# Four layer normalisations per batch move from VectorE to GpSimd in an adaptive-norm attention and mixture-of-experts block

## The chip, the cores and the metric

The kernel runs on one core of a Trainium2 chip (trn2). A core has TensorE (PE) for matrix products, VectorE (DVE), ScalarE (ACT) and GpSimd (POOL) for the rest, and SyncE (SP), which issues most transfers here. Each engine works through its own instruction stream in order, and the engines meet at semaphores. The metric is the time of one execution in microseconds on the device, lower is better. A profiled execution also leaves a trace with every instruction's start and duration.

## What is computed

The input x has 32 batches of 256 rows of 128 values. Each batch has six modulation rows, made from a condition vector (`mod` below); all weights are float32.

```python
h = _layernorm(x) * (1 + ca) + sa                       # norm a
x = x + ga * linear_attention(h)                        # softmaxed q and k, ctx = k^T v, y = q ctx
h = _layernorm(x) * (1 + cb) + sb                       # norm b
x = x + gb * _L0_ffn_ref(h)

def _L0_ffn_ref(x):
    xn = _ln(x, ln1_g, ln1_b)                           # norm c
    attn = softmax(q k^T / sqrt(8))                     # 16 heads of width 8
    x = x + (attn v) @ Wo + bo
    xt = _ln(x, ln2_g, ln2_b)                           # norm d
    expert = argmax(softmax(xt @ gate_w))               # one of 8 experts per row
    moe = gelu(xt @ W1[expert] + b1) @ W2[expert] + b2
    rm = gelu(xt @ rW1 + rb1) @ rW2 + rb2               # shared expert, all rows
    return x + moe * gate * coef0 + rm * coef1
```

So every batch passes four layer normalisations, a to d.

## The kernel before, in words

A batch is two tiles of 128 rows (`TPB` = 2). The first part of the program is a pipeline written out by hand: `drive` runs 39 iterations t, and in iteration t stage s works on batch t - s. The stages are LOAD 0 (load x, norm a), FRONT 1 (linear attention), NORM 2 (norms b and c, q and k), SPREAD 3 (v, and the spreading of q and k over heads by a trip through HBM), MAX 4 (scores for the row maxima), EXP 5 (scores again, exponentials, probabilities times v), BACK 6 (output projection, norm d, gate logits) and ROUTE 7 (slots of the rows in the experts' lists). From iteration 6 to 31 all stages up to BACK are at work.

Each iteration has 16 slots, one per head. On each engine a slot issues the head's own work first (on TensorE `scores` for MAX and `scores_t` for EXP, on VectorE the maximum L1231, on ScalarE the exponential L949), and then the small jobs of the other stages whose slot it is: the tables `JOBS` and `STEPS` give job names and slots. There is no scheduler behind it: the order of the code, slot by slot, is each engine's order. TensorE's scores of slot h wait until the maximum of slot h - 2 has left their bank.

The order of jobs around the change, by slot:

- slot 8 att_out (TensorE), slot 9 stats_d, slot 11 norm_d, slot 13 moe_in_T (TensorE transposes the result of norm d; ScalarE scales it), slot 15 logits
- slot 12 stats_a, slot 14 lin_out (TensorE L721, VectorE L1276, GpSimd L1594 and L1596) and norm_a, slot 0 of the next iteration x_T (TensorE transposes the result of norm a)
- slot 0 stats_b, slot 3 norm_b, slot 6 stats_c, slot 8 norm_c, slot 12 h_T (TensorE transposes the result of norm c)

A normalisation has three steps: VectorE takes mean and variance (`moments`, L1153 and L1156), GpSimd makes the inverse deviation (`rstd`, L1495 and L1497, the latter a power of -0.5), and VectorE subtracts the mean and multiplies (`normalise`, L1162), one instruction of 128x128 per tile. In slot 9 GpSimd goes on after `rstd` with two operations on res (L1620 and L1623). In iterations 11 to 34 GpSimd also issues two indirect DMAs, the scatters of `scatter_tile` (L1585), in slots 4 and 10, that send kept rows to their experts' lists.

The rows after norm d are needed twice: at once for the gate logits, and later by the scatters and the shared expert. The kernel before has small tiles `xm` (rows) and `xmT` (transposed), and GpSimd copies them into the long arrays `keep` (L1626, slot 11) and `moe_in_T` (L1629, slot 14); the semaphore `kept` counts those copies.

After the pipeline come the shared expert's first groups, the experts' tiles (71 of them in a loop) and the output; the change does not touch them but for one wait on `kept`.

Of the kernel before, what the change touches and what calls it, by code (L numbers as in the profile page):

```python
# [33 lines left out]
P = 128  # L34
# [121 lines left out]
def adaln_block(nc, x_d, c_d, wmod_d, wqkv_lin_d, wo_lin_d, bo_lin_d, vec_d, wqkv_d, bqk_d, bv_d, wo_d, bo_d,  # L156
                wlog_d, blog_d, w1_d, b1_d, w2_d, b2_d, out_d):
    with ExitStack() as ctx:
# [112 lines left out]
        x3 = take([TPB, D])  # L271
        xm = take([TPB, D])
        xmT = take([S])
        rows_in = xm[0:NVEC, 0, :]
        mod_ga = take([1, D])
# [47 lines left out]
        def sems(names):  # L323
# [10 lines left out]
         k_max_ready, recips, y_scaled, x1_ready, h_scaled, h2_ready, qk_split, split_stored, qk_spread, oT_ready,  # L334
         o_rec_ready, h2b_ready, x3_scaled, res_ready, kept) = sems(
             "x_loaded ga_loaded modb_loaded gb_loaded max_full max_done exp_full exp_done pv_done q_max_ready "
             "k_max_ready recips y_scaled x1_ready h_scaled h2_ready qk_split split_stored qk_spread oT_ready "
             "o_rec_ready h2b_ready x3_scaled res_ready kept")
        stats_a, stats_b, stats_c, stats_d = (sem(f"stats_{x}") for x in "abcd")
# [124 lines left out]
        def vec(n):  # L464
            return vecs_T[:, n:n + 1]
# [136 lines left out]
        def _(pe):  # L602
# [143 lines left out]
            def back(t, slot):  # L746
# [16 lines left out]
                if slot == SLOT["moe_in_T"]:  # L763
                    pe.wait_ge(norm_d, 2 * b + 2)
                    transpose_tiles(t, "moe_in_T", [xm[:, n, :] for n in range(TPB)])
                if slot == SLOT["logits"]:
                    w = open_bank(t, "logits")
                    taken(pe, t, "moe_in_T")
                    for n in range(TPB):
                        last = pe.matmul(w[:, n * NL:(n + 1) * NL], xmT[:, n * P:(n + 1) * P], w_log[:],  # L770
                                         start=True, stop=True)
                    close_bank("logits", last)
# [16 lines left out]
            def shared_up(g, cs):  # L789

                for c in cs:
                    if g == 0 and c == 0:
                        pe.wait_ge(exp_done, B * HEADS)
                        pe.wait_ge(shared_loaded, 16 * len(SHARED_WEIGHTS))
                    if g == 0 and c == 0:
                        pe.wait_ge(kept, 2 * FILL * GB)
                    if g * FC + c >= 2:
                        pe.wait_ge(gelu_done, g * FC + c - 1)
                    pe.matmul(up_bank(g, c)[:], w_shared[:, c * P:(c + 1) * P], group_cols(g), start=True, stop=True  # L799
                              ).then_inc(up_full, 1)  # L800
# [106 lines left out]
        def _(act):  # L907
# [131 lines left out]
            def back(t, slot):  # L1039
                b = t - BACK  # L1040
                if slot == SLOT["ctx_T"]:
                    full(act, t, "ctx_T")
                    free(act.activation(o_T[:], bank_of("ctx_T")[:, 0:S], ACT.Copy), "ctx_T")
                if slot == SLOT["moe_in_T"]:
                    full(act, t, "moe_in_T")
                    wait(act, kept, 2 * b)
                    free(act.activation(xmT[:], bank_of("moe_in_T")[:, 0:S], ACT.Identity, bias=vec(LN2B),
                                        scale=vec(LN2G)), "moe_in_T")
# [52 lines left out]
        def _(dve):  # L1101
# [55 lines left out]

            def normalise(dst, src, mv, rs, b, rstd, norm):

                dve.wait_ge(rstd, 2 * b + 2)  # L1160
                for n in range(TPB):
                    dve.tensor_scalar(dst[:, n:n + 1, :], src(n), mv[:, n, 0:1], rs[:, n:n + 1], ALU.subtract, ALU.mult  # L1162
                                      ).then_inc(norm, 1)

            def route_wait(g, op):
# [53 lines left out]
            def iteration(t, r):  # L1219
# [4 lines left out]
                for slot in range(HEADS):  # L1224
# [17 lines left out]
                    if active(t, LOAD) and slot == SLOT["stats_a"]:  # L1242
                        wait_apart(dve, x_loaded, 16 * (t - LOAD) + 16)
                        moments(lambda n: tile(res, t, n), st_a, mv_a, t, stats_a, mean_a)
                    if active(t, LOAD) and slot == SLOT["norm_a"]:
                        if active(t, FRONT):
                            full(dve, t, "x_T")
                        normalise(xn, lambda n: tile(res, t, n), mv_a, rs_a, t, rstd_a, norm_a)
                    if t - 1 in ROUTE_AT:
# [30 lines left out]
            def norm(t, slot):  # L1280
                b = t - NORM
                if slot == SLOT["stats_b"]:
                    wait_apart(dve, x1_ready, b + 1)
                    moments(lambda n: tile(res, b, n), st_b, mv_b, b, stats_b, mean_b)
                if slot == SLOT["norm_b"]:
                    normalise(h_norm, lambda n: tile(res, b, n), mv_b, rs_b, b, rstd_b, norm_b)
                if slot == SLOT["stats_c"]:
                    wait_apart(dve, h2_ready, b + 1)
                    moments(lambda n: tile(keep, b, n), st_c, mv_c, b, stats_c, mean_c)
                if slot == SLOT["norm_c"]:  # L1290
                    normalise(xc, lambda n: tile(keep, b, n), mv_c, rs_c, b, rstd_c, norm_c)

# [11 lines left out]
            def back(t, slot):  # L1304
# [16 lines left out]
                if slot == SLOT["stats_d"]:  # L1321
                    taken(dve, t, "att_out")
                    moments(lambda n: x3[:, n:n + 1, :], st_d, mv_d, b, stats_d, mean_d)
                if slot == SLOT["norm_d"]:
                    wait(dve, kept, 2 * b)
                    normalise(xm, lambda n: x3[:, n:n + 1, :], mv_d, rs_d, b, rstd_d, norm_d)
                if slot == SLOT["logits"]:
# [148 lines left out]
        def _(pool):  # L1476
# [15 lines left out]
            def rstd(mv, rs, b, mean, ready):  # L1492
# [4 lines left out]
                pool.tensor_tensor(rs[:], rs[:], half_neg[:], ALU.pow).then_inc(ready, 1)  # L1497

            def split_max(b, half):

# [9 lines left out]
            def iteration(t, r):  # L1510
# [5 lines left out]
                if t == BACK:  # L1516
                    pool.wait_ge(slots_stored, 16)
                    pool.memset(before[:, 0, 0, :], 0.0).then_inc(before_ready, 1)
# [19 lines left out]
                for slot in range(HEADS):  # L1538
# [19 lines left out]
                    if active(t, LOAD) and slot == SLOT["stats_a"]:  # L1558
                        rstd(mv_a, rs_a, t, mean_a, rstd_a)
                    if t in ROUTE_AT and slot == PRE["count"]:  # L1560
                        count_before(ROUTE_AT[t])
# [17 lines left out]
            def scatter_tile(g, i):  # L1579

                first, n = ROUTED[g]
                if i == 0:
                    pool.wait_ge(route_step, ROUTE_OPS * (g + 1))
                    pool.wait_ge(kept, 2 * (first + n))
                pool.indirect_dma_start(  # L1585
# [12 lines left out]
            def norm(t, slot):  # L1598
                b = t - NORM
                if slot == SLOT["stats_b"]:  # L1600
                    rstd(mv_b, rs_b, b, mean_b, rstd_b)
                if slot == SLOT["norm_b"]:
                    wait_apart(pool, norm_b, 2 * b + 2)
                    wait_apart(pool, modb_loaded, 16 * b + 16)
# [4 lines left out]
                if slot == SLOT["stats_c"]:  # L1609
                    rstd(mv_c, rs_c, b, mean_c, rstd_c)  # L1610

            def back(t, slot):
# [11 lines left out]
                if slot == SLOT["norm_d"]:  # L1624
                    wait_apart(pool, norm_d, 2 * b + 2)
                    pool.tensor_copy(batch(keep, b), xm[:]).then_inc(kept, 1)  # L1626
                if slot == SLOT["keep_T"]:
                    taken(pool, t, "moe_in_T", wait_apart)
                    pool.tensor_copy(moe_in_T[:, bass.ds(b * S, S)], xmT[:]).then_inc(kept, 1)  # L1629

# [73 lines left out]
```

## Time and profile before

| | |
|---|---|
| median of 3 runs | 1099.7 us (1097.02 to 1099.82) |
| profiled execution | 1098.6 us, span of its trace 1096.8 us |
| TensorE's mean granted clock in it | 0.936 |
| instructions | 25488 |
| busy: TensorE, VectorE, ScalarE, GpSimd | 962.4, 813.8, 667.7, 614.5 us |

The span runs from the first to the last recorded instruction; the execution's own time has a little around it. Busy time of TensorE is modelled from the instructions' ends. The granted clock is a share of TensorE's full clock of 2.4 GHz; 0.50 is its lower level, 1.2 GHz. Spans on GpSimd are rough. The pipeline fills about the first 810 us.

### The profile page before, as it was taken

What the parts mean: (1) busy time and instruction counts of PE and PEld (TensorE: products, weight loads), DVE (VectorE), ACT (ScalarE), POOL (GpSimd) and SP (SyncE); (2) the same over time, 40 slices, a digit from 0 to 9 for tenths busy, and PEclk for the clock granted to TensorE, in tenths of its full rate; (3) what the DMA queues carried; (4) which work ended last, traced back from release to release, by engine and by line L of the source; (5) the groups of instructions that cost most, each with busy time, mean ns of one, the idle gap of its engine ahead of it and who ended that gap; (6) DMA issues with size and microseconds to landing.
All of it is one profiled execution on the core that took longest, in us unless ns stands there. A gap on an engine that the chain in (4) does not pass through costs nothing.

```text
span 1096.8 us, 25488 instructions
## 1 busy us (share of the span) xinstructions
PE 962.4 (88%) x7774; PEld 690.4 (63%) x7774; DVE 813.8 (74%) x2223; ACT 667.7 (61%) x1616; POOL 614.5 (56%) x1113
## 2 busy tenths in 40 slices
PE   3678899999889998999988999898889789999797
PEld 1455666666566665666656666565456689998575
DVE  3468888988879998898888999886534356664796
ACT  1227666766667767676666776665454567776332
POOL 0435555666666776676666677665365145454700
PEclk7559999999999999999999999999699899999999
DMA  3142333232333333332233333333042242221621
GB/s 86 51 118 82 88 96 96 82 86 82 95 94 106 89 86 98 108 99 86 82 94 96 104 94 85 91 86 92 22 143 83 63 99 67 65 74 53 181 68 58
DMA packets 103541, 96.77 MB, mean 88 GB/s; under 512 B 11013, under 2 KB 95255, under 8 KB 98823
## 3 DMA queue, kind: packets, MB, share of 16 engines
q1 hardware_dynamic: 93687, 83.23, 27.1%
q0 software_dynamic: 4576, 9.42, 2.5%
q10 hardware_dynamic: 5168, 2.75, 1.1%
q8 instruction: 57, 0.93, 0.4%
q14 instruction: 53, 0.43, 0.1%
HBM read 67.78 MB, written 26.71 MB: 86 GB/s over the span
## 4 chain that ended last, share of the span: by engine, by line
PE 61%; DVE 17%; ACT 7%; issue 6%; DMA 5%; SPq 2%; POOL 1%; DVEq 0%; ACTq 0%; POOLq 0%
PE bank L675 9%; PE bank L653 7%; DVE arena L1231 7%; PE bank L882 5%; PE bank L642 5%; PE bank L872 5%; PE bank L630 5%; PE bank L810 4%; DVE arena L1162 4%; PE bank L799 4%; PE bank L691 3%; PE bank L710 2%; PE bank L734 2%; ACT arena L1002 2%; ACT arena L949 2%
## 5 line engine op out<-in xcount | busy, mean ns | idle before, releaser
L949 ACT ACTIVATE arena<-bank 128x512 f32<-128x512 f32 x512 | 303.6, 601 | 177.1 <-PE bank L642 172.7
L1231 DVE TENSOR_REDUCE arena<-bank 128x2 f32<-128x512 f32 x512 | 341.7, 680 | 93.0 <-PE bank L653 87.1
L653 PE MATMUL bank<-big 72*128 72x256 bf16 x1024 | 204.2, 282 | 26.6 <-DVE arena L1231 15.2
L642 PE MATMUL bank<-big 75*128 75x256 bf16 x1024 | 198.5, 275 | 2.7 <-ACT arena L949 1.8
L653 PEld LDWEIGHTS bank<-big 72*128 72x128 bf16 x1024 | 82.8, 101 | 117.1 <-issue 46.3
L675 PE MATMUL bank<-arena 128*32 128x256 f32 x2048 | 146.7, 407 | 0.8 <-ACT arena L949 0.6
L1649 POOL DMA_INDIRECT moe_out<-arena x71 | 70.9, 998 | 92.8 <-DVE arena L1403 80.6
L642 PEld LDWEIGHTS bank<-big 75*128 75x128 bf16 x1024 | 99.9, 99 | 21.3 <-ACT arena L949 4.0
L630 PE MATMUL bank<-ident,arena 128*128 128x128 f32 x512 | 93.8, 286 | 20.7 <-DVE arena L1162 11.7
L1078 ACT ACTIVATE arena<-bank,arena 128x128 f32<-128x128 f32 x284 | 81.2, 369 | 36.4 <-PE bank L872 36.3
L926 ACT ACTIVATE arena<-bank,vecs_T 128x512 f32<-128x512 f32 x64 | 43.9, 688 | 74.5 <-PE bank L799 72.9
L675 PEld LDWEIGHTS bank<-arena 128*32 128x32 f32 x2048 | 56.0, 114 | 52.8 <-issue 28.0
L630 PEld LDWEIGHTS bank<-ident,arena 128*128 128x128 f32 x512 | 59.5, 145 | 38.9 <-issue 32.1
L1585 POOL DMA_INDIRECT sorted_tokens<-keep,slot_u x64 | 69.9, 1092 | 21.2 <-issue 11.0
L872 PE MATMUL bank<-arena 128*128 128x128 f32 x568 | 78.7, 283 | 2.2 <-ACT arena L1069 1.8
L882 PE MATMUL bank<-arena 128*128 128x128 f32 x568 | 75.5, 277 | 0.0
L872 PEld LDWEIGHTS bank<-arena 128*128 128x128 f32 x568 | 71.2, 197 | 3.8 <-ACT arena L1069 2.0
L810 PEld LDWEIGHTS bank<-w_shared,arena 128*128 128x128 f32 x512 | 60.6, 196 | 15.9 <-issue 10.8
L1495 POOL TENSOR_SCALAR rs_d<-mv_d 128x2 f32<-128x2 f32 x32 | 7.0, 220 | 113.1 <-DVE mv_d L1156 113.1
L882 PEld LDWEIGHTS bank<-arena 128*128 128x128 f32 x568 | 69.3, 193 | 0.1
L810 PE MATMUL bank<-w_shared,arena 128*128 128x128 f32 x512 | 61.8, 280 | 8.3 <-DVE arena L1452 6.7
L1383 DVE COPY arena<-big 128x1156 f32 x71 | 54.3, 764 | 11.2 <-issue 1.6
(197 smaller groups left out, 1900.6 us busy)
## 6 DMA issues: line engine op xcount, KB each, us to landing
big<-split_qk SPq DMA_DIRECT2D x192, 192.0 KB
split_qk<-arena SPq DMA_DIRECT2D x64, 192.0 KB, 2.3
arena<-sorted_tokens SPq DMA_DIRECT2D x71, 64.5 KB
res<-in_x SPq DMA_DIRECT2D x32, 128.0 KB, 2.5
arena<-mod_rows SPq DMA_DIRECT2D x64, 64.0 KB, 2.9
arena<-mod_rows SPq DMA_DIRECT2D x32, 128.0 KB, 3.1
big<-in_w SPq DMA_DIRECT2D x16, 256.0 KB, 5.1
big<-moe_out SPq DMA_DIRECT2D x8, 512.0 KB, 6.9
```

The lines of the kernel that those rows point to most:

```text
L630: last = pe.transpose(w[0:src.shape[1], n * P:(n + 1) * P], src, ident[:])
L642: last = pe.matmul(exp_bank[h % 2][:, k * S:(k + 1) * S], k_all[0:ALL_ROWS, buf, h, k * P:(k + 1) * P], q_all[0:ALL_ROWS, buf, h, :], star ...
L653: last = pe.matmul(max_bank[h % 2][:, q * S:(q + 1) * S], q_all[0:QK_ROWS, buf, h, q * P:(q + 1) * P], k_all[0:QK_ROWS, buf, h, :], start= ...
L675: last = pe.matmul(o_bank[h // HALF][32 * j:32 * j + 32, g * S:(g + 1) * S], va[:, buf, k, h * VW:h * VW + 32], probs[:, probs_slot(ring, ...
L810: last = pe.matmul(down_bank(g)[:, m * D:(m + 1) * D], hid[:, g % 2, c, m * P:(m + 1) * P], w_shared[:, FFN + c * P:FFN + (c + 1) * P], st ...
L872: last = pe.matmul(bank[2 + n][:, c * P:(c + 1) * P], staged[:, n, c * P:(c + 1) * P], tile_T[:, n, :], start=True, stop=True)
L882: last = pe.matmul(bank[6 + n % 2][:, 0:D], hid_moe[:, n, c, :], staged[:, n, FFN + c * P:FFN + (c + 1) * P], start=(c == 0), stop=(c == F ...
L949: act.activation(probs[:, probs_slot(r, slot), :], exp_bank[slot % 2][:], ACT.Exp, scale=ATT_SCALE).then_inc(exp_done, 1)
L1078: act.activation(hid_moe[:, n, c, :], bank[2 + n][:, c * P:(c + 1) * P], ACT.Gelu, bias=staged[:, n, WB1 + c:WB1 + c + 1]).then_inc(moe_ge ...
L1231: dve.tensor_reduce(neg_max[:, slot // HALF, :, slot % HALF], max_bank[slot % 2][:].rearrange("p (q k) -> p q k", q=TPB), AX.X, ALU.max, n ...
L1585: pool.indirect_dma_start(sorted_dram, bass.IndirectOffsetOnAxis(ap=slot_u[:, g % 2, i:i + 1], axis=0), keep[:, first * TPB + i, :], None) ...
L1649: pool.indirect_dma_start(moe_dram, bass.IndirectOffsetOnAxis(ap=meta_slot[:, n:n + 1], axis=0), y_out[:, n, :], None).then_inc(moe_scatte ...
```

## The change

`normalise` moves from VectorE's program to GpSimd's and is called there in the same four slots. Within a slot GpSimd's order is the order of its code: in slot 3 norm_b stands ahead of the two modulation operations, in slot 8 norm_c follows the second-half work on the maxima, in slot 11 norm_d is alone, and in slot 14 norm_a follows lin_out. norm_d writes straight into `keep`, ScalarE writes the scaled transposes straight into `moe_in_T`, and TensorE's transposes and logits read these; `xm`, `xmT`, both copies and the semaphore `kept` go. The store of cleaning rows, which starts from the memory of `moe_in_T`, is now waited for by ScalarE ahead of the first batch's transposes; before, GpSimd waited for it.

```diff
@@ TensorE
                 if slot == SLOT["moe_in_T"]:
                     pe.wait_ge(norm_d, 2 * b + 2)
-                    transpose_tiles(t, "moe_in_T", [xm[:, n, :] for n in range(TPB)])
+                    transpose_tiles(t, "moe_in_T", [keep[:, b * TPB + n, 0:D] for n in range(TPB)])
@@ ScalarE
                 if slot == SLOT["moe_in_T"]:
                     full(act, t, "moe_in_T")
-                    wait(act, kept, 2 * b)
-                    free(act.activation(xmT[:], bank_of("moe_in_T")[:, 0:S], ACT.Identity, bias=vec(LN2B),
+                    if b == 0:
+                        act.wait_ge(slots_stored, 16)
+                    free(act.activation(moe_in_T[:, b * S:(b + 1) * S], bank_of("moe_in_T")[:, 0:S], ACT.Identity, bias=vec(LN2B),
                                         scale=vec(LN2G)), "moe_in_T")
@@ VectorE
-            def normalise(dst, src, mv, rs, b, rstd, norm):
-
-                dve.wait_ge(rstd, 2 * b + 2)
-                for n in range(TPB):
-                    dve.tensor_scalar(dst[:, n:n + 1, :], src(n), mv[:, n, 0:1], rs[:, n:n + 1], ALU.subtract, ALU.mult
-                                      ).then_inc(norm, 1)
...
-                if slot == SLOT["norm_d"]:
-                    wait(dve, kept, 2 * b)
-                    normalise(xm, lambda n: x3[:, n:n + 1, :], mv_d, rs_d, b, rstd_d, norm_d)
@@ GpSimd
+            def normalise(dst, src, mv, rs, b, rstd, norm):
+
+                wait_apart(pool, rstd, 2 * b + 2)
+                for n in range(TPB):
+                    pool.tensor_scalar(dst(n), src(n), mv[:, n, 0:1], rs[:, n:n + 1], ALU.subtract, ALU.mult
+                                       ).then_inc(norm, 1)
...
+                    if active(t, LOAD) and slot == SLOT["norm_a"]:
+                        if active(t, FRONT):
+                            full(pool, t, "x_T")
+                        normalise(lambda n: xn[:, n:n + 1, :], lambda n: tile(res, t, n), mv_a, rs_a, t, rstd_a, norm_a)
...
                 if slot == SLOT["norm_b"]:
+                    wait(pool, h2_ready, b)
+                    normalise(lambda n: h_norm[:, n:n + 1, :], lambda n: tile(res, b, n), mv_b, rs_b, b, rstd_b, norm_b)
...
+                if slot == SLOT["norm_c"]:
+                    if b:
+                        full(pool, t - 1, "h_T")
+                    normalise(lambda n: xc[:, n:n + 1, :], lambda n: tile(keep, b, n), mv_c, rs_c, b, rstd_c, norm_c)
...
                 if slot == SLOT["norm_d"]:
-                    wait_apart(pool, norm_d, 2 * b + 2)
-                    pool.tensor_copy(batch(keep, b), xm[:]).then_inc(kept, 1)
-                if slot == SLOT["keep_T"]:
-                    taken(pool, t, "moe_in_T", wait_apart)
-                    pool.tensor_copy(moe_in_T[:, bass.ds(b * S, S)], xmT[:]).then_inc(kept, 1)
+                    normalise(lambda n: tile(keep, b, n), lambda n: x3[:, n:n + 1, :], mv_d, rs_d, b, rstd_d, norm_d)
```

Two pieces of the instruction order show it, both of iteration 13. Rows are line, operation, output and input by the program's names (`arena` holds the small tiles, `res` the running rows), shape, and a count. First GpSimd before, from stats_d (slot 9) to the subtraction of the first part (slot 15):

```order
L1495 TENSOR_SCALAR rs_d<-mv_d 128x2
L1497 TENSOR_TENSOR rs_d<-rs_d,half_neg 128x2
L1620 TENSOR_TENSOR arena<-arena 128x256
L1623 TENSOR_TENSOR res<-res,arena 128x256
L1585 DMA sorted_tokens<-keep,slot_u 68480x129
L1626 COPY keep<-arena 128x2x128
L1495 TENSOR_SCALAR rs_a<-mv_a 128x2
L1497 TENSOR_TENSOR rs_a<-rs_a,half_neg 128x2
L1594 TENSOR_TENSOR arena<-arena 128x256
L1596 TENSOR_TENSOR res<-res,arena 128x256
L1629 COPY moe_in_T<-arena 128x256
L1553 TENSOR_TENSOR arena<-arena 128x512
```

There norm_d's copy to keep (L1626) and the copy to moe_in_T (L1629) wait in line; the normalisations themselves are not on this engine.

GpSimd after the change, the same stretch with the new program's line numbers (L1482 is `normalise`, L1574 the scatter, L1583 and L1585 are lin_out's two operations):

```order
L1474 TENSOR_SCALAR rs_d<-mv_d 128x2
L1476 TENSOR_TENSOR rs_d<-rs_d,half_neg 128x2
L1615 TENSOR_TENSOR arena<-arena 128x256
L1618 TENSOR_TENSOR res<-res,arena 128x256
L1574 DMA sorted_tokens<-keep,slot_u 68480x129
L1482 TENSOR_SCALAR keep<-arena,mv_d,rs_d 128x128 x2
L1474 TENSOR_SCALAR rs_a<-mv_a 128x2
L1476 TENSOR_TENSOR rs_a<-rs_a,half_neg 128x2
L1583 TENSOR_TENSOR arena<-arena 128x256
L1585 TENSOR_TENSOR res<-res,arena 128x256
L1482 TENSOR_SCALAR arena<-res,mv_a,rs_a 128x128 x2
L1538 TENSOR_TENSOR arena<-arena 128x512
```

The pair on norm_d (output keep) stands where the first copy stood, behind the two operations of slot 9 and the scatter of slot 10; the pair on norm_a stands behind the two operations of lin_out, and the second copy is gone.

VectorE before, from the maximum of slot 9 to norm_a in slot 14:

```order
L1231 TENSOR_REDUCE arena<-bank 128x2
L1153 BN_STATS st_d<-arena 128x6 x2
L1156 BN_AGGR mv_d<-st_d 128x2 x2
L1231 TENSOR_REDUCE arena<-bank 128x2 x2
L1271 TENSOR_SCALAR arena<-bank,arena 128x128
L1162 TENSOR_SCALAR arena<-arena,mv_d,rs_d 128x128 x2
L1231 TENSOR_REDUCE arena<-bank 128x2
L1153 BN_STATS st_a<-res 128x6 x2
L1156 BN_AGGR mv_a<-st_a 128x2 x2
L1231 TENSOR_REDUCE arena<-bank 128x2 x2
L1276 SCALAR_TENSOR_TENSOR arena<-bank,arena,b_lo 128x128 x2
L1162 TENSOR_SCALAR arena<-res,mv_a,rs_a 128x128 x2
```

Both pairs of L1162 stand between maxima here.

VectorE after the change, the same stretch (L1221 is the maximum, L1262 lin_out):

```order
L1221 TENSOR_REDUCE arena<-bank 128x2
L1150 BN_STATS st_d<-arena 128x6 x2
L1153 BN_AGGR mv_d<-st_d 128x2 x2
L1221 TENSOR_REDUCE arena<-bank 128x2 x2
L1257 TENSOR_SCALAR arena<-bank,arena 128x128
L1221 TENSOR_REDUCE arena<-bank 128x2
L1150 BN_STATS st_a<-res 128x6 x2
L1153 BN_AGGR mv_a<-st_a 128x2 x2
L1221 TENSOR_REDUCE arena<-bank 128x2 x2
L1262 SCALAR_TENSOR_TENSOR arena<-bank,arena,b_lo 128x128 x2
```

The two pairs of L1162 in this stretch are gone, and the maximum of slot 12 follows L1257 (lin_m) at once; the rest keeps its order.

## Rows read from the trace of the kernel before

**Rows 1.** The page's part 1: busy us, share of the span, instructions.

```profile
PE 962.4 (88%) x7774; PEld 690.4 (63%) x7774; DVE 813.8 (74%) x2223; ACT 667.7 (61%) x1616; POOL 614.5 (56%) x1113
```

**Rows 2.** Chain that ended last, whole span: norm_d's pairs (start us, us, what).

```profile
122.04 1.26 DVE arena L1162 x2
...
466.09 1.35 DVE arena L1162 x2
...
697.66 1.35 DVE arena L1162 x2
...
721.51 1.35 DVE arena L1162 x2
```

**Rows 3.** Chain that ended last, 438 to 463 us, around slots 11 to 14.

```profile
443.84 1.35 DVE arena L1162 x2
...
445.85 0.39 PE bank L653 x2
...
446.47 0.45 PE bank L721 x4
```

**Rows 4.** Timeline, GpSimd, 441 to 451 us (start, us, engine, line, operation, idle before).

```profile
443.57 0.73 POOL L1620 TENSOR_TENSOR arena<-arena 128x256 f32<-128x256 f32 x1
444.38 0.73 POOL L1623 TENSOR_TENSOR res<-res,arena 128x256 f32<-128x256 f32 x1
445.28 1.11 POOL L1585 DMA_INDIRECT sorted_tokens<-keep,slot_u  x1 [0.17 <-issue]
446.41 0.41 POOL L1626 COPY keep<-arena 128x256 f32<-128x256 f32 x1
...
448.24 0.76 POOL L1594 TENSOR_TENSOR arena<-arena 128x256 f32<-128x256 f32 x1 [0.42 <-DVE arena L1276]
449.07 0.73 POOL L1596 TENSOR_TENSOR res<-res,arena 128x256 f32<-128x256 f32 x1
```

**Rows 5.** Timeline, all engines, 438 to 450 us: moe_in_T, lin_out on VectorE, x_T.

```profile
445.35 0.38 PE L630 MATMUL bank<-ident,arena 128*128 128x128 f32 x2
...
447.56 0.60 DVE L1276 SCALAR_TENSOR_TENSOR arena<-bank,arena,b_lo 128x128 f32<-128x128 f32 x2
...
449.13 0.44 PE L630 MATMUL bank<-ident,arena 128*128 128x128 f32 x2
```

**Rows 6.** Groups by line and form, VectorE: the normalisations (busy us, mean ns, idle before).

```profile
L1162 DVE TENSOR_SCALAR arena<-arena,mv_d,rs_d 128x128 f32<-128x128 f32 x64 | 43.8, 724 | 2.6 <-POOL rs_d L1497 2.4
L1162 DVE TENSOR_SCALAR arena<-res,mv_b,rs_b 128x128 f32<-128x128 f32 x64 | 40.8, 678 | 2.2 <-POOL rs_b L1497 2.2
L1162 DVE TENSOR_SCALAR arena<-res,mv_a,rs_a 128x128 f32<-128x128 f32 x64 | 31.8, 540 | 1.2 <-POOL rs_a L1497 1.2
...
L1162 DVE TENSOR_SCALAR arena<-keep,mv_c,rs_c 128x128 f32<-128x128 f32 x64 | 18.8, 336 | 2.1 <-POOL rs_c L1497 2.1
```

**Rows 7.** Groups by line and form, GpSimd: short and long operations of each kind.

```profile
L1503 POOL CAST arena<-arena 128x16 bf16<-128x16 f32 x128 | 24.8, 194 | 11.5 <-DVE arena L1231 7.4
...
L1506 POOL TENSOR_TENSOR arena<-arena 128x16 f32<-128x16 f32 x64 | 14.0, 219 | 5.2
...
L1626 POOL COPY keep<-arena 128x256 f32<-128x256 f32 x32 | 13.1, 408 | 1.1 <-DVE arena L1162 0.2
...
L1495 POOL TENSOR_SCALAR rs_d<-mv_d 128x2 f32<-128x2 f32 x32 | 7.0, 220 | 113.1 <-DVE mv_d L1156 113.1
```

**Rows 8.** Busy time in one stretch (clock behind POOL), and TensorE's longest wait.

```profile
507.00:508.00 1.00, 1.00 (x6) 0.81 (x4) 0.40 (x2) 0.28 (x1) 0.00 (x0) 0.50 0.55 188
```

```profile
PE bank L702 <- ACT arena L1007: 39.9, 32, 1.4
```

**Rows 9.** Chain that ended last, 14 to 95 us: from lin_out to x_T.

```profile
31.33 0.46 DVE arena L1276 x2
...
32.92 0.70 PE bank L630 x2
```

**Rows 10.** Chain that ended last, 738 to 812 us: a load.

```profile
739.54 8.10 DMA big<-split_qk
```

More of the change, by code:

```diff
@@ L271, in adaln_block @@
         x3 = take([TPB, D])
-        xm = take([TPB, D])
-        xmT = take([S])
-        rows_in = xm[0:NVEC, 0, :]
+        rows_in = x3[0:NVEC, 0, :]
         mod_ga = take([1, D])
@@ L334, in adaln_block @@
          k_max_ready, recips, y_scaled, x1_ready, h_scaled, h2_ready, qk_split, split_stored, qk_spread, oT_ready,
-         o_rec_ready, h2b_ready, x3_scaled, res_ready, kept) = sems(
+         o_rec_ready, h2b_ready, x3_scaled, res_ready) = sems(
              "x_loaded ga_loaded modb_loaded gb_loaded max_full max_done exp_full exp_done pv_done q_max_ready "
              "k_max_ready recips y_scaled x1_ready h_scaled h2_ready qk_split split_stored qk_spread oT_ready "
-             "o_rec_ready h2b_ready x3_scaled res_ready kept")
+             "o_rec_ready h2b_ready x3_scaled res_ready")
         stats_a, stats_b, stats_c, stats_d = (sem(f"stats_{x}") for x in "abcd")
@@ L769, in back @@
                     for n in range(TPB):
-                        last = pe.matmul(w[:, n * NL:(n + 1) * NL], xmT[:, n * P:(n + 1) * P], w_log[:],
+                        last = pe.matmul(w[:, n * NL:(n + 1) * NL], moe_in_T[:, b * S + n * P:b * S + (n + 1) * P], w_log[:],
                                          start=True, stop=True)
@@ L794, in shared_up @@
                         pe.wait_ge(shared_loaded, 16 * len(SHARED_WEIGHTS))
-                    if g == 0 and c == 0:
-                        pe.wait_ge(kept, 2 * FILL * GB)
                     if g * FC + c >= 2:
@@ L1244, in iteration @@
                         moments(lambda n: tile(res, t, n), st_a, mv_a, t, stats_a, mean_a)
[L1245 to L1248, printed above, removed]
                     if t - 1 in ROUTE_AT:
@@ L1284, in norm @@
                     moments(lambda n: tile(res, b, n), st_b, mv_b, b, stats_b, mean_b)
-                if slot == SLOT["norm_b"]:
-                    normalise(h_norm, lambda n: tile(res, b, n), mv_b, rs_b, b, rstd_b, norm_b)
                 if slot == SLOT["stats_c"]:
@@ L1289, in norm @@
                     moments(lambda n: tile(keep, b, n), st_c, mv_c, b, stats_c, mean_c)
-                if slot == SLOT["norm_c"]:
-                    normalise(xc, lambda n: tile(keep, b, n), mv_c, rs_c, b, rstd_c, norm_c)
             def spread(t, slot, buf):
@@ L1516, in iteration @@
                 if t == BACK:
-                    pool.wait_ge(slots_stored, 16)
                     pool.memset(before[:, 0, 0, :], 0.0).then_inc(before_ready, 1)
@@ L1583, in scatter_tile @@
                     pool.wait_ge(route_step, ROUTE_OPS * (g + 1))
-                    pool.wait_ge(kept, 2 * (first + n))
+                    pool.wait_ge(norm_d, 2 * (first + n))
                 pool.indirect_dma_start(
```

## The prediction

> **What bounds the kernel now.** I read the busy line first, then the chain of work that ended last, then the order of time in one iteration. The busy line [rows 1] puts TensorE at 88% and VectorE at 74%; GpSimd has 56%. That alone suggests that work taken off VectorE is welcome, but it does not say whether VectorE is ever the one that is waited for.
>
> The chain does. In it one pair of VectorE normalisations (the fourth, norm_d) returns once per iteration. It starts at 122.04 us for the first time (iteration 6) and at 721.51 us for the last (iteration 32), 27 starts in all, 23.06 us apart on average [rows 2]. At a granted clock of 1.00 an iteration takes 466.09 - 443.84 = 22.25 us [rows 2, 3]; a slower one, as the last, takes 721.51 - 697.66 = 23.85 us. I work in the iteration around 443 us. There the chain leaves TensorE once for VectorE: norm_d holds it from 443.84 for 1.35 us, the maximum of slot 12 follows, and TensorE's scores of slot 14 start at 445.85 [rows 3]. From there TensorE is continuous up to slot 5 of the next iteration. So VectorE does cost something here, but little: TensorE was at the transposes of moe_in_T (slot 13) from 445.35 for 0.38 us, to 445.73 [rows 5]. Only 0.12 us passes before slot 14. That, times 26 iterations, is 3 us: all that a faster VectorE can give back at this place.
>
> **The change, part by part.** *VectorE loses eight instructions per batch.* They cost 0.72, 0.68, 0.54 and 0.34 us each for norm_d, b, a and c [rows 6], 4.6 us per batch. Of that only the 0.12 us above lies on the chain.
>
> *What one costs on GpSimd* is not in the trace: it has no tensor_scalar of 128x128 there. Call it x. The lower bound is the copy: 0.19 us at 16 elements and 0.41 us at 256 [rows 7], so 0.29 us at 128. The upper bound is the operation with two tensor inputs: 0.22 us at 16 and 0.73 us at 256 [rows 4, 7], so 0.46 us at 128. A tensor_scalar of 2 elements takes 0.22 us [rows 7]; with the copy's 0.9 ns for each of 126 more it comes to 0.33 us. It is nearest to the copy, having one tensor input; for the two operands read per partition I take x = 0.35 us.
>
> The Trainium skill, GPSIMD Engine Reference, "Engine selection", advises VectorE for elementwise work, GpSimd being about half as fast with two inputs and at line rate with one. By the line-rate half an estimate is near my 0.35, by the other near the upper bound; the first gives the sum below and the second 11 us more. The copies of [rows 7] agree with line rate.
>
> *norm_d, the decisive move.* On VectorE it only had to wait for the inverse deviation. On GpSimd it stands, in program order, behind two tensor operations on res (L1620, L1623) and, in iterations 11 to 34, behind a scatter. These take the engine to 445.11 and 446.39 [rows 4]; that the scatter really occupies it is seen in the copy behind it (L1626), whose input was ready at 445.19 and which starts only at 446.41. So norm_d now ends at 446.39 + 2x. TensorE is queued behind it: its in-order stream stops at slot 13's transposes, and all later scores, lin_out and x_T stop with it. With 0.07 us for the signal and 0.38 us for the transposes, slot 14 starts at 446.39 + 0.70 + 0.07 + 0.38 = 447.54 instead of 445.85: **1.69 us** later (0.99 + 2x). Without a scatter it is 445.11 + 1.15 - 445.85 = **0.41 us**.
>
> *norm_a, the second wait.* On VectorE it followed L1276 directly. Now it stands behind the two res operations of lin_out, L1594 and L1596. Measured within the old slot 14, lin_out leaves TensorE at 446.47 + 0.45 = 446.92 [rows 3]. VectorE, without its backlog, takes L1276 from 447.00 to 447.60 instead of 448.16 [rows 5]. GpSimd follows 0.08 us later as it does now: 447.68 + 0.76 + 0.07 + 0.73 = 449.24 [rows 4], then 2x and a signal of 0.06 us. x_T can start at 450.00 instead of 449.13 [rows 5]: **0.87 us** (0.17 + 2x), on top of the first wait, as it starts from the delayed slot 14.
>
> *norm_b and norm_c* cost nothing. Their consumers wait far longer: the transposes h_T of norm_c come in slot 12 and the end of norm_c in slot 8. They are hidden by four slots of TensorE's work; without that cover they would cost at most 2x, 0.7 us each.
>
> *The copies* that go (L1626, L1629, 0.41 us and about as much) lie on GpSimd off the chain; the second one's place is taken by norm_a. Reading keep instead of a packed tile, and writing the long moe_in_T, keeps the shape of each instruction. I take nothing; a bound from TensorE's own spread of 0.38 and 0.44 us for two transposes [rows 5] is 0.06 us per batch, 2 us in all. The wait of ScalarE on slots_stored is for a store of iteration 3 and is over by iteration 6. No DMA is added; the scatters of a batch are read three iterations and more after its norm_d.
>
> **Sum.** Iterations 11 to 32 have the scatter: 22 x 1.69 = 37.2 us. Iterations 6 to 10 do not: 5 x 0.41 = 2.1. norm_a delays x_T in iterations 6 to 31: 26 x 0.87 = 22.6. Before that, the second batch's x_T follows lin_out directly in the chain: L1276 ends at 31.79 and x_T starts at 32.92 [rows 9]; with both res operations and norm_a between, 31.79 + 0.08 + 1.56 + 0.70 + 0.06 = 34.19, so 1.3 us, and 0.87 us each in iterations 4 and 5, 3.0 us together. After iteration 32 loads hide much (a load of big of 8.10 us is on the chain at 739.54 [rows 10]); I take 3 us for the one or two waits for norm_d that show. That makes 67.9 us.
>
> *The clock.* In the iterations of 23.8 us and more, 10 of the 26 steps between those starts, TensorE's granted clock falls to 0.50, its 1.2 GHz level, for some microseconds after the wait for k_exp, as at 507 us [rows 8]. Each costs 23.85 - 22.25 = 1.6 us, 16 us now. That wait is in every iteration (32 times, longest 1.4 us [rows 8]), so it alone does not decide. The two new waits are about as long, so I expect falls more often, 13 instead of 10: 5 us. In all 1098.6 + 67.9 + 4.9, or **1171 us**. The profiled execution's 1098.6 us (span 1096.8 and 1.8 around it) lies 1.1 us under the median of 1099.7, which is no difference here: 0.3%, or 3.3 us, is about what a measurement tells from no change.
>
> **The rivals.** *The clock falls in every iteration.* For it: two more waits per iteration. Against: a fall after norm_d's wait would lengthen work that the next wait covers in part. 26 instead of 13 falls: 1192 us. Chance 0.20.
>
> *The clock stops falling*, because the new period no longer brings the same stretch together: 1166.5 - 16 = 1150 us. Chance 0.20.
>
> The Trainium skill, TensorE: Matmul & The Clock Gate, "The HAM clock gate", ties the half rate to an idle TensorE, which speaks for the first of these two; the trace shows the fall after a wait, but not after each.
>
> *GpSimd's tensor_scalar is far dearer*, because its two operands are read per partition: at x = 0.73 us, the price of a whole two-tile operation, 106 executions (2 x 53 waits counted above) add 0.38 us each: 1211 us. No row speaks for it. Chance 0.08.
>
> *Faster.* The recorded span of the scatter and of L1620 and L1623 is longer than they hold the engine, and norm_d lands before TensorE reaches slot 13. This decides at 445.28: with rs_d ready shortly before L1620's start at 443.57, only 1.0 us may lie between, against 2.8 us in the rows. Then VectorE's 0.12 us per iteration comes back (3 us), and with it the clock's falls (16 us): 1080 us. The copy's late start speaks against it. Chance 0.03. *No change*, the pieces cancelling near 1099 us: 0.02.
>
> **How the numbers follow.** My case has 0.47; its own range is 1160 to 1183 us, from x at 0.29 (106 x 0.06 = 6 us less) and at 0.46 us (12 us more) and the odd clock fall. The range of 8 in 10 adds the two clock rivals: 1166.5 - 16 - 6 = 1144 and 1192 + 12 = 1204. Slower by over 0.3% has 0.95, within it 0.02, faster 0.03.
>
> **What would show it.** The trace after should have TensorE's transposes of moe_in_T waiting for GpSimd's norm_d some 1.8 us in iterations with a scatter and 0.5 us without, and those of x_T waiting for norm_a about 0.9 us; iterations near 24.8 us; a 128x128 tensor_scalar on GpSimd near 0.35 us; VectorE's busy time lower by about 135 us with its waits for scores longer. I am wrong if those transposes find their input ready, if x is outside 0.29 to 0.46 us, or if the granted clock changes sides in most iterations.

## The result, and the profile after

The changed kernel takes 1280.92 us (median, 1277.95 to 1285.02) against 1098.49 us before on the same chip: a ratio of 1.166, with a 95% interval of 1.163 to 1.170. It is slower, as forecast, but by 182 us and not by 72.

The busy line of the page after answers [rows 1]:

```profile
PE 1061.1 (83%) x7774; PEld 749.5 (59%) x7774; DVE 712.1 (56%) x1967; ACT 679.0 (53%) x1616; POOL 792.7 (62%) x1305
```

VectorE lost 102 us of busy time, fewer than the 135 of [rows 6]: recorded spans of neighbouring instructions overlap (a pair of 0.72 us each took 1.35 us in [rows 3]) and the busy line counts an overlap once, and the maxima grew by 5 us. TensorE has exactly as many instructions as before and yet 98.7 us more of busy time. The same instructions took longer: that is the clock, and it is the first thing to see here. The rest of the loss is waiting. TensorE's longest waits after (us in total, times, longest):

```profile
PE bank L628 <- POOL keep L1482: 71.3, 30, 3.0
PE bank L700 <- ACT arena L1003: 43.0, 32, 1.4
PE bank L628 <- POOL arena L1482: 34.0, 15, 11.0
```

The first is the wait of moe_in_T's transposes for norm_d and the third that of x_T for norm_a; L1482 is the moved normalisation. The second is the wait for k_exp, 39.9 us before [rows 8]. Before, the wait for norm_a or norm_d was 11.7 us, nearly all of it the start of the program:

```profile
PE bank L630 <- DVE arena L1162: 11.7, 2, 10.1
```

So 71.3 + 34.0 - 11.7 = 93.6 us of new waiting, and with 98.7 us of longer matmuls 192 us, of which 182 show in the time.

What one normalisation costs on GpSimd (groups by line and form; busy us, mean ns), answering [rows 6, 7]:

```profile
L1482 POOL TENSOR_SCALAR arena<-keep,mv_c,rs_c 128x128 f32<-128x128 f32 x64 | 50.8, 799 | 0.6 <-issue 0.4 <-POOL rs_c L1476 0.2
L1482 POOL TENSOR_SCALAR keep<-arena,mv_d,rs_d 128x128 f32<-128x128 f32 x64 | 50.7, 796 | 1.5
```

It is 0.80 us, where I had 0.35 and 0.46 at most; GpSimd's other large rows kept theirs within a few per cent. Work of VectorE at the same time is not the reason: 59 of norm_d's 64 instructions ran while VectorE was busy for under a fifth of them, at 0.796 us on average, and 38 of norm_b's while it was busy for over four fifths, at 0.800. GpSimd's order ahead of the norm_d that starts at 619.31 us (timeline), answering [rows 4]:

```profile
616.45 0.73 POOL L1615 TENSOR_TENSOR arena<-arena 128x256 f32<-128x256 f32 x1
617.25 0.73 POOL L1618 TENSOR_TENSOR res<-res,arena 128x256 f32<-128x256 f32 x1
618.14 1.11 POOL L1574 DMA_INDIRECT sorted_tokens<-keep,slot_u  x1 [0.17 <-issue]
619.31 1.58 POOL L1482 TENSOR_SCALAR keep<-arena,mv_d,rs_d 128x128 f32<-128x128 f32 x2
```

The queue is the one forecast: two operations on res, the scatter, then norm_d. The chain shows what stands behind it, here from the norm_d of the iteration before, at 590.00 us, to that one (start us, us, what), answering [rows 3]:

```profile
590.00 1.59 POOL keep L1482 x2
591.60 0.04 issue
591.64 0.44 PE bank L628 x2
592.08 0.22 PE bank L651 x2
592.30 0.22 PE bank L640 x2
592.52 0.52 PE bank L719 x4
593.04 1.76 PE bank L732 x4
594.81 0.43 PE bank L651 x2
595.24 0.43 PE bank L640 x2
...
597.77 1.87 PE bank L673 x16
...
619.31 1.59 POOL keep L1482 x2
```

From one norm_d to the next it is 619.31 - 590.00 = 29.3 us, against 22.25 before. A pair of scores (L651 or L640) goes from 0.22 to 0.43 us when the wait is over, lin_out's neighbour L732 takes 1.76 us, and probabilities times v (L673) 1.87 where the same group takes 1.00 at 604.33 us. The granted clock says why (one row per microsecond: busy time and instructions of TensorE, its weight loads, VectorE, ScalarE and GpSimd, then the clock, then the DMA's share and GB/s):

```profile
594.00:595.00 1.00, 1.00 (x4) 0.54 (x4) 0.00 (x0) 0.15 (x1) 0.92 (x2) 0.50 0.00 0
...
611.00:612.00 1.00, 1.00 (x9) 0.78 (x12) 0.00 (x0) 0.28 (x1) 0.77 (x1) 0.50 0.51 180
...
620.00:621.00 1.00, 0.05 (x1) 0.05 (x1) 0.00 (x0) 0.00 (x0) 1.00 (x3) 0.53 0.09 29
```

At 594 us it is at its lower level behind norm_d's wait, at 611 us behind the wait for k_exp, and at 620 us it falls while TensorE still stands waiting for the next norm_d. Read in steps of half a microsecond over the full pipeline (130 to 880 us), the clock falls 44 times and TensorE spends 239 us at half rate; before (130 to 740 us) it was 10 falls and 34 us. Ahead of each of the 10, the last stretch of over 0.4 us in which TensorE stood was the wait for k_exp; ahead of the 44 it was the wait for norm_d 20 times, for k_exp 17 times and for norm_a 7 times.

### The profile page after: what moved, and what is told of

It reads as the page before. It is cut to its first block, busy times and chain, and to the rows that moved or that the text cites. A ratio compares the mean times of both kernels' runs of the same rounds, so it can differ in the third digit from the quotient of the medians.

```text
span 1278.3 us, 25425 instructions
## 1 busy us (share of the span) xinstructions
PE 1061.1 (83%) x7774; PEld 749.5 (59%) x7774; DVE 712.1 (56%) x1967; ACT 679.0 (53%) x1616; POOL 792.7 (62%) x1305
## 4 chain that ended last, share of the span: by engine, by line
PE 59%; POOL 16%; DVE 10%; ACT 5%; issue 5%; DMA 3%; SPq 1%; DVEq 0%; POOLq 0%; ACTq 0%
PE bank L673 11%; PE bank L651 7%; PE bank L640 5%; PE bank L628 5%; PE bank L878 5%; PE bank L868 4%; PE bank L806 4%; POOL keep L1482 4%; DVE arena L1221 4%; PE bank L795 3%; PE bank L732 2%; PE bank L689 2%; POOL sorted_tokens L1574 2%; POOL arena L1482 2%; PE bank L708 2%
## 5 line engine op out<-in xcount | busy, mean ns | idle before, releaser
L1221 DVE TENSOR_REDUCE arena<-bank 128x2 f32<-128x512 f32 x512 | 346.7, 685 | 304.3 <-PE bank L651 299.7
L651 PE MATMUL bank<-big 72*128 72x256 bf16 x1024 | 222.0, 303 | 16.2 <-DVE arena L1221 13.7
L640 PE MATMUL bank<-big 75*128 75x256 bf16 x1024 | 219.6, 300 | 1.3 <-ACT arena L945 0.9
L673 PE MATMUL bank<-arena 128*32 128x256 f32 x2048 | 177.2, 475 | 0.1
L651 PEld LDWEIGHTS bank<-big 72*128 72x128 bf16 x1024 | 91.8, 108 | 115.3 <-issue 60.8
L640 PEld LDWEIGHTS bank<-big 75*128 75x128 bf16 x1024 | 109.5, 108 | 29.9 <-issue 4.6
L628 PE MATMUL bank<-ident,arena 128*128 128x128 f32 x448 | 85.5, 299 | 39.6 <-POOL arena L1482 34.0
L673 PEld LDWEIGHTS bank<-arena 128*32 128x32 f32 x2048 | 62.0, 127 | 65.9 <-issue 49.6
L1574 POOL DMA_INDIRECT sorted_tokens<-keep,slot_u x64 | 69.8, 1091 | 19.3 <-issue 10.9
L628 PE MATMUL bank<-ident,keep 128*128 128x128 f32 x64 | 18.4, 382 | 71.3 <-POOL keep L1482 71.3
L795 PE MATMUL bank<-moe_in_T,w_shared 128*128 128x512 f32 x128 | 62.1, 616 | 0.0
```

What stands on the lines that cost most here:

```text
L628: last = pe.transpose(w[0:src.shape[1], n * P:(n + 1) * P], src, ident[:])
L640: last = pe.matmul(exp_bank[h % 2][:, k * S:(k + 1) * S], k_all[0:ALL_ROWS, buf, h, k * P:(k + 1) * P], q_all[0:ALL_ROWS, buf, h, :], star ...
L651: last = pe.matmul(max_bank[h % 2][:, q * S:(q + 1) * S], q_all[0:QK_ROWS, buf, h, q * P:(q + 1) * P], k_all[0:QK_ROWS, buf, h, :], start= ...
L673: last = pe.matmul(o_bank[h // HALF][32 * j:32 * j + 32, g * S:(g + 1) * S], va[:, buf, k, h * VW:h * VW + 32], probs[:, probs_slot(ring, ...
L1221: dve.tensor_reduce(neg_max[:, slot // HALF, :, slot % HALF], max_bank[slot % 2][:].rearrange("p (q k) -> p q k", q=TPB), AX.X, ALU.max, n ...
L1574: pool.indirect_dma_start(sorted_dram, bass.IndirectOffsetOnAxis(ap=slot_u[:, g % 2, i:i + 1], axis=0), keep[:, first * TPB + i, :], None) ...
```

## The experiments

Two theories were open. **Waits**: the time is lost where TensorE stands for norm_d and norm_a, and the sizes are off only because an instruction costs 0.80 us. **Clock**: a large part of it is lost behind these waits, when TensorE runs at its lower level.

**One norm at a time.** e1 to e4 keep the long destinations of the change and leave out the copies, and choose the engine for each norm. The edit for e1 against the changed kernel, with every norm on VectorE in its old place, is shown for norm_d; the other three move back alike. The hunks of e2 to e4 are shown against e1, and the same lines leave VectorE's program there:

```diff
@@ VectorE
+                if slot == SLOT["norm_d"]:
+                    normalise(lambda n: tile(keep, b, n), lambda n: x3[:, n:n + 1, :], mv_d, rs_d, b, rstd_d, norm_d)
...
@@ GpSimd
-                if slot == SLOT["norm_d"]:
-                    normalise(lambda n: tile(keep, b, n), lambda n: x3[:, n:n + 1, :], mv_d, rs_d, b, rstd_d, norm_d)
```

*e1.* 

> All four normalisations stay on VectorE; only the two copies go (norm_d writes keep, ScalarE writes moe_in_T). Theory 'the move of norm_d and norm_a costs it all': 1095 to 1099 us, as before, since the copies were off the chain. Rival 'reading keep and writing the long moe_in_T costs as well': above 1110 us.

Measured: 1100.06 us, ratio 1.003 (0.999 to 1.007). The copies and the long destinations are worth nothing that can be measured; the whole loss comes from the move of the arithmetic.

*e2*, norm_b and norm_c only:

```diff
@@ GpSimd
                 if slot == SLOT["norm_b"]:
+                    wait(pool, h2_ready, b)
+                    normalise(lambda n: h_norm[:, n:n + 1, :], lambda n: tile(res, b, n), mv_b, rs_b, b, rstd_b, norm_b)
...
+                if slot == SLOT["norm_c"]:
+                    if b:
+                        full(pool, t - 1, "h_T")
+                    normalise(lambda n: xc[:, n:n + 1, :], lambda n: tile(keep, b, n), mv_c, rs_c, b, rstd_c, norm_c)
```

> Only norm_b and norm_c on GpSimd, copies gone. With 0.80 us per instruction, as the trace after shows, GpSimd has 3.2 us more per iteration ahead of consumers that wait four slots or more. Theory 'only what TensorE is queued behind costs': 1094 to 1103 us. Rival 'GpSimd is too full and everything behind it is late': 20 us or more above before.

Measured: 1092.68 us, ratio 0.997 (0.9945 to 0.9999). That is a little under the range expected. Half of the moved work, at 0.80 us an instruction, costs nothing that can be measured.

*e3*, norm_d only:

```diff
@@ GpSimd
                 if slot == SLOT["norm_d"]:
+                    normalise(lambda n: tile(keep, b, n), lambda n: x3[:, n:n + 1, :], mv_d, rs_d, b, rstd_d, norm_d)
```

> Only norm_d on GpSimd, copies gone. Wait theory with 0.80 us: 22 x 2.59 + 5 x 1.31 us, and 4 us in the tail, about 1166 us. Theory 'the clock falls behind each long wait': the same and about 1.6 to 3 us in each of 27 iterations, 1190 to 1220 us.

Measured: 1244.26 us, ratio 1.137 (1.133 to 1.141). That is more than either theory gave; 1166 us for the waits alone is far off.

*e4*, norm_a only:

```diff
@@ GpSimd
+                    if active(t, LOAD) and slot == SLOT["norm_a"]:
+                        if active(t, FRONT):
+                            full(pool, t, "x_T")
+                        normalise(lambda n: xn[:, n:n + 1, :], lambda n: tile(res, t, n), mv_a, rs_a, t, rstd_a, norm_a)
```

> Only norm_a on GpSimd, copies gone. VectorE keeps norm_d, so lin_out is as late as before; x_T waits 448.24 + 1.56 + 1.60 + 0.06 - 449.13 = 2.3 us in 26 iterations, and 4 us in the first ones: about 1163 us. Theory 'the clock falls behind each long wait': 1180 to 1210 us.

Measured: 1214.02 us, ratio 1.108 (1.104 to 1.111), 4 us above the clock theory's range. Together e3 and e4 lose 147 and 117 us, the full change only 182: the two overlap. In e4 TensorE waits for norm_a in each iteration:

```profile
PE bank L628 <- POOL arena L1495: 73.7, 31, 11.3
```

In the full change that wait is 34.0 us in 15 times (above), because TensorE, slowed down behind norm_d's wait, reaches x_T late enough to find norm_a done in about half of the iterations; e7 below shows it from the other side.

**Position.** e5 has all four on GpSimd at full price, but norm_d and norm_a straight behind their inverse deviation:

```diff
                         rstd(mv_a, rs_a, t, mean_a, rstd_a)
-                    if active(t, LOAD) and slot == SLOT["norm_a"]:
                         if active(t, FRONT):
                             full(pool, t, "x_T")
...
                     rstd(mv_d, rs_d, b, mean_d, rstd_d)
+                    normalise(lambda n: tile(keep, b, n), lambda n: x3[:, n:n + 1, :], mv_d, rs_d, b, rstd_d, norm_d)
...
-                if slot == SLOT["norm_d"]:
-                    normalise(lambda n: tile(keep, b, n), lambda n: x3[:, n:n + 1, :], mv_d, rs_d, b, rstd_d, norm_d)
```

> All four on GpSimd at their price, but norm_d and norm_a stand straight behind their inverse deviation, ahead of the operations on res and the scatter. Theory 'the queue ahead of them costs': norm_d ends at 443.61 + 1.60 us and TensorE hardly waits for it; norm_a ends near 450.5, 1.4 us late, and lin_out's operations behind it another 0.5 us: about 1145 us. Rival 'the price alone, wherever it stands': 1250 us or more.

Measured: 1171.68 us, ratio 1.067 (1.059 to 1.074). Position alone gives back 109 us: the wait for norm_d is down to 0.6 us in all. What is left is norm_a, which stands behind the scatter and the operations on res that norm_d has pushed back, 56.1 us in 31 waits (11 of them the start of the program), with 32 clock falls. The 1145 us had no term for the falls.

**Price.** e6 replaces the operands per partition by numbers, and e11 drops the second operation in norm_a and norm_c:

```diff
-                    pool.tensor_scalar(dst(n), src(n), mv[:, n, 0:1], rs[:, n:n + 1], ALU.subtract, ALU.mult
+                    pool.tensor_scalar(dst(n), src(n), 0.01, 1.01, ALU.subtract, ALU.mult
```

> As after, but each normalisation on GpSimd subtracts 0.01 and multiplies by 1.01, two numbers in the instruction, in place of the mean and the inverse deviation read per partition (so it leaves the normalising out). If the two operands per partition are the price, an instruction falls from 0.80 to about 0.33 us and the time to the forecast's 1165 to 1190 us. If the two operations are, it stays at 0.80 us and 1281 us.

Measured: 0.65 us an instruction, 1233.69 us, ratio 1.121 (1.113 to 1.128). Neither theory of the price holds: numbers make it cheaper by 0.15 us, not by 0.47. Over the 106 executions that the prediction counted that is 16 us, and the time fell by 47: over the full pipeline the time at half rate went from 239 to 164 us.

```diff
+                if norm is norm_a or norm is norm_c:
+                    for n in range(TPB):
+                        left = 0.01 if norm is norm_a else mv[:, n, 0:1]
+                        pool.tensor_scalar(dst(n), src(n), left, None, ALU.subtract).then_inc(norm, 1)
+                    return
```

> As after, but norm_a subtracts only a number (0.01) and norm_c subtracts only the mean; the scaling of both is left out. It prices the parts of the 0.80 us: if each operation costs a pass over the row, norm_a takes about 0.40 us; if the operand per partition costs 0.07 us more, norm_c takes 0.47 us. If the number of operations doesn't matter, both stay near 0.65 to 0.80 us. For the time nothing is predicted but less than 1281 us.

The groups of e11 (busy us, mean ns): full form, one operation with an operand per partition, one operation with a number.

```profile
L1487 POOL TENSOR_SCALAR keep<-arena,mv_d,rs_d 128x128 f32<-128x128 f32 x64 | 50.6, 793 | 1.7
L1484 POOL TENSOR_SCALAR arena<-keep,mv_c 128x128 f32<-128x128 f32 x64 | 38.3, 604 | 0.6 <-issue 0.4 <-POOL rs_c L1476 0.2
L1484 POOL TENSOR_SCALAR arena<-res 128x128 f32<-128x128 f32 x64 | 33.1, 534 | 0.1
```

So an operand per partition costs 0.07 us, the second operation 0.12 us with a number (0.65 against 0.53) and 0.19 us with its operand. The bulk is neither: the simplest tensor_scalar takes 0.53 us for 128 elements, above the copy of twice the length at 0.41 us [rows 7]. The run, one execution, took 1235.29 us.

**Clock.** e7 gives TensorE something to do in its wait for norm_d, as after otherwise:

```diff
+                    spin = open_bank(t, "moe_in_T")
+                    for n in range(12):
+                        pe.matmul(spin[:], ones[:], ident_half[:].unsqueeze(1).to_broadcast([P, 4, P]), start=True, stop=True)
                     pe.wait_ge(norm_d, 2 * b + 2)
```

> As after, with 12 bfloat16 products of 128x512 by TensorE into the free bank ahead of its wait for norm_d (some 2.6 us at a granted clock of 1.00, less than the wait; their result is overwritten). Clock theory: the clock no longer falls behind that wait, each iteration is about 3 us shorter, 1200 to 1220 us. Wait theory: nothing to gain, 1281 us or more.

Measured: 1249.38 us, ratio 1.135 (1.126 to 1.143): faster than after by 32 us with 384 matmuls added, though 29 us above the range expected. With the clock up behind norm_d, TensorE reached x_T early and stood there for norm_a instead, 60.2 us in 32 waits. No fall is left behind norm_d's wait; of 31, 20 come behind norm_a's and 11 behind k_exp's. So e8 fills the wait in the kernel that has only this one, e3:

```diff
+                    spin = open_bank(t, "moe_in_T")
+                    for n in range(12 if 11 <= t <= 34 else 5):
+                        pe.matmul(spin[:], ones[:], ident_half[:].unsqueeze(1).to_broadcast([P, 4, P]), start=True, stop=True)
```

> Only norm_d on GpSimd, as e3, with bfloat16 products of 128x512 ahead of TensorE's wait for it: 12 in iterations 11 to 34 (some 2.6 us, the length of the wait), 5 elsewhere; their result is overwritten. Clock theory: the clock stays at 1.00 behind the wait and what is left is the wait itself, 1160 to 1180 us. Rival 'something else in the moved norm_d costs, as reading keep': 1225 us or more, as e3.

Measured: 1154.41 us, ratio 1.051 (1.046 to 1.057), 90 us under e3, with more work. The chain of e3 behind norm_d:

```profile
579.62 1.60 POOL keep L1497 x2
581.23 0.04 issue
581.27 0.69 PE bank L628 x2
581.96 0.43 PE bank L651 x2
582.38 0.43 PE bank L640 x2
582.81 0.85 PE bank L719 x4
583.66 1.71 PE bank L732 x4
...
588.17 1.87 PE bank L673 x16
```

And that of e8, where L764 is the added work:

```profile
568.16 2.59 PE bank L764 x12
570.76 0.43 PE bank L628 x2
571.19 0.22 PE bank L651 x2
571.41 0.22 PE bank L640 x2
571.63 0.45 PE bank L719 x4
572.07 0.90 PE bank L732 x4
...
574.43 1.03 PE bank L673 x16
```

From the scores on, nearly every instruction takes about half of e3's time, and yet the transposes start as late as in e3, 2.6 us behind the scores ahead of them. The granted clock in the stretch of L673, e3 first:

```profile
589.00:590.00 1.00, 1.00 (x13) 0.19 (x6) 0.00 (x0) 0.00 (x0) 0.77 (x5) 0.50 0.00 0
574.00:575.00 1.00, 1.00 (x16) 0.61 (x18) 1.00 (x4) 1.00 (x3) 0.43 (x2) 1.00 0.07 20
```

Falls in the full pipeline went from 35 to 5. This is the run that separates the theories: of e3's 147 us, 90 go with the clock and 57 stay with the wait.

e12 does it for all three waits of the changed kernel: 12 products ahead of norm_d as in e8, 6 ahead of norm_a, 4 ahead of k_exp.

```diff
+                    spin = open_bank(t, "x_T")
+                    for n in range(6 if t >= 7 else 0):
+                        pe.matmul(spin[:], ones[:], ident_half[:].unsqueeze(1).to_broadcast([P, 4, P]), start=True, stop=True)
                     pe.wait_ge(norm_a, 2 * b + 2)
...
                     w = open_bank(t, "qk_T")
+                    for n in range(4):
+                        pe.matmul(w[:], ones[:], ident_half[:].unsqueeze(1).to_broadcast([P, 4, P]), start=True, stop=True)
```

> As after (all four on GpSimd), with bfloat16 products in all three long waits of TensorE: 12 ahead of norm_d (5 in iterations without a scatter), 6 ahead of norm_a, 4 ahead of k_exp. If the time that the change costs is its two waits plus clock falls behind all three, the falls go and the waits stay: 22.25 + 2.59 + 1.77 = 26.6 us an iteration, 1098.6 - 16 + 22 x 2.59 + 5 x 1.31 + 26 x 1.77 + 10 = 1195 us, 1180 to 1210. If the clock is only part of it: above 1230 us.

Measured: 1192.40 us, ratio 1.087 (1.080 to 1.094), and no clock fall between 130 and 820 us. From one x_T to the next (timeline, TensorE):

```profile
586.15 0.44 PE L628 MATMUL bank<-ident,arena 128*128 128x128 f32 x2 [0.45 <-POOL arena L1490]
...
612.55 0.44 PE L628 MATMUL bank<-ident,arena 128*128 128x128 f32 x2 [0.44 <-POOL arena L1490]
```

26.4 us an iteration, where the waits alone gave 26.6. The sum of the prediction, with 0.80 us put in for x, holds to 3 us once the clock is taken out: 1195 us was expected. TensorE still waits for norm_a, as the rows show, and norm_d's transposes still start only when norm_d ends, so the added products did not lengthen the waits.

**A version that beats both.** The kernel before loses time to its own falls, behind the wait for k_exp. e9 is e2 and e10 is the kernel before, each with the 4 products of the last hunk above.

> Only norm_b and norm_c on GpSimd, as e2, with 4 such products (0.85 us) in TensorE's wait for k_exp, once the bank is free. If the 10 or so clock falls of the kernel before come from this wait, they go: 1092 minus 16, 1074 to 1082 us. If not, 1090 us or more.

Measured: 1089.69 us, ratio 0.993 (0.990 to 0.996). One fall is left, but the time is above the range expected.

> The kernel before with the same 4 products in the wait for k_exp. Falls gone: 1080 to 1086 us. Falls not from this wait: 1097 us or more.

Measured: 1085.97 us, ratio 0.989 (0.984 to 0.993): the fastest of all the runs, and 11 us under the kernel before on the same chip. One fall between 130 and 735 us. That e9 gains less than e10 isn't settled; their intervals overlap, so a loss from norm_b and norm_c on GpSimd is not shown either.

## Why the prediction was wrong, point by point

- **What bounds the kernel; VectorE gives back almost nothing.** Held. VectorE lost 102 us of busy time and no run turned that into a gain beyond e2's 0.3%.
- **norm_d stands behind two operations and a scatter, and TensorE's stream behind norm_d.** Held in place and order; the rows of the timeline above are the forecast ones, and e5 shows that the position is what costs.
- **x = 0.35 us, 0.29 to 0.46.** Failed. It is 0.80 us. The step that failed is the interpolation between neighbours: I took the tensor_scalar of 2 elements and the slope of the copy. e11 shows that neither the operands nor the second operation explains it; a single operation with a number is at 0.53 us already. The tensor_scalar of 2 elements [rows 7] is of the same kind, one operation with a number, and from its 0.22 us to 0.53 the slope is about 2.5 ns an element, where I took the copy's 0.9 (itself drawn from a cast of 16 elements and a copy of 256). The rival "far dearer" had the size nearly right, 0.73 us with a chance of 0.08, but not the reason: without the operands per partition the price falls only to 0.65 (e6). I had argued it away with "no row speaks for it"; no row spoke against it either. Why a tensor_scalar costs so much more per element than a copy is not shown. With 0.80 us the two waits are 2.59 and 1.77 us an iteration, and the same sum gives about 110 us instead of 62. The wait itself came out so: TensorE stood 2.58 us for norm_d in almost every iteration with a scatter, where 1.8 was forecast.
- **norm_a a second wait on top of the first.** Held where the clock stays up (e12, 26.4 us an iteration), not in the changed kernel itself, where the slow TensorE covers about half of it.
- **The clock, 5 us.** Failed, and it is the larger miss. I read from [rows 8] that the fall follows a wait and not every time, and then took three more falls, a number that no row gave, at 1.6 us each. There were 34 more, and they lasted longer: e12 against after gives 1281 - 1192 = 89 us for the clock in the changed kernel, e10 against before 11 us in the old one, 78 us net. The rival "falls in every iteration" had the sign and one fall an iteration; it is nearer to 44 in 27. The trace of before held the hint: there a wait of 1.4 us was followed by a fall in 10 iterations of 26, and the wait for norm_d came to 2.6 us.
- **norm_b and norm_c, the copies, the long destinations: nothing.** Held (e1, e2).
- **The start, 3 us, and the end, 3 us.** Both short. TensorE's first product with w_log comes at 134.3 us instead of 126.3, 8 us later, and from iteration 32's to iteration 37's it takes 112.6 us instead of 101.7, 11 us more. The second batch's x_T starts at 36.27 us, 3.35 us later than [rows 9] where I had 1.3. With 0.80 us for x my own sum there gives 2.2, and the rest is the first batch's norm_a, which I had not counted: its x_T starts at 20.69 us instead of 19.57.

Filling the waits splits the loss of 182 us into 106 us of waits (e12 less e10, with no fall and one in the full pipeline) and 78 us net of clock. That the two make up the whole is no proof, as both are differences among the same four kernels. What bears them out stands apart: the sum with 0.80 us gives about 110 us for the waits, and the 205 us more at half rate can cost at most half of that, 102 us, of which part passes while TensorE stands anyway, as at 620 us above. The busy line and the list of waits put 99 us on the matmuls and 94 on the waits instead, since slow matmuls fill part of norm_a's wait.

Each of the two errors alone would have left the range, by estimate: 106 executions at 0.45 us more are 48 us, so 1219 us, and 78 us of clock in place of 5 are 1244 us. The upper end of 1204 us had taken 26 falls and 0.46 us together, and both were too small.

The Trainium skill, TensorE: Matmul & The Clock Gate, "The HAM clock gate", says that the gate sets the rate by how busy TensorE has been; e8 and e12 agree, as useless work in the waits took the falls from 35 to 5 and from 44 to none. The Trainium skill, GPSIMD Engine Reference, "Engine selection", has one-input operations at about line rate; for tensor_scalar the trace differs, 0.53 us for 128 elements, and the measurement decides.

## What to carry to other kernels

Work moved from a busy engine to a freer one is paid for in the new engine's queue: look at what stands ahead of it there and what the third engine, in order, holds behind it. Where TensorE is the bound, price a new wait twice, once as the wait and once as the slow matmuls after it, which here cost 78 us net on top of 106, and in e3 more than the wait itself. And an operation that has no row in the trace deserves a wide price, or a measurement of its own.

## What the runs showed of the hardware that I had not expected

- A tensor_scalar on GpSimd over 128x128 float32 takes 0.80 us with two operations and operands per partition, 0.65 with two numbers, 0.60 with one operand per partition and 0.53 with one number. A copy of 128x256 takes 0.41 and a two-tensor operation of 128x256 takes 0.73 us: two such operations over both tiles would cost 1.46 us, an estimate from these rows, where the pair of tensor_scalars costs 1.59.
- VectorE takes 0.34 to 0.72 us for the same instruction, by which of the four norms it is [rows 6]: the cheapest is under half of GpSimd's 0.80, the dearest only a tenth below it. No run here shows what sets the four apart.
- Four useless bfloat16 products in a wait of 1.4 us made a tuned kernel 1.1% faster, as TensorE then stayed at its upper clock through the full pipeline but for one fall.
